# Expert outputs scattered by groups of three chunks without common tokens, into one tensor

### What is the reference?

```python
def _L1_ffn_ref(hidden_states, router_weight, expert_bias, w1, w2, sw1, sw2):
    E, K, H, F = (64, 6, 128, 64)
    B, S = (1, 256)
    T = B * S
    CAP = 2 * ((T * K + E - 1) // E)
    x = hidden_states.reshape(-1, h)
    scores = jax.nn.sigmoid(x @ router_weight.T)
    _, top_idx = jax.lax.top_k(scores + expert_bias[None, :], K)
    top_scores = jnp.take_along_axis(scores, top_idx, axis=1)
    probs = top_scores / (jnp.sum(top_scores, axis=-1, keepdims=True) + 1e-20)
    ...
    slot = jnp.where(valid, sorted_e * CAP + pos, E * CAP)
    xs = jnp.zeros((E * CAP + 1, h), x.dtype).at[slot].set(x[token_of])
    xs = xs[:-1].reshape(E, CAP, h)
    hmid = jax.nn.gelu(jnp.einsum('ech,ehf->ecf', xs, w1), approximate=True)
    y = jnp.einsum('ecf,efh->ech', hmid, w2).reshape(E * CAP, h)
    pair_w = jnp.where(valid, probs.reshape(-1)[order], 0.0)
    y_pair = y[jnp.minimum(slot, E * CAP - 1)] * pair_w[:, None]
    out = jnp.zeros((t, h), x.dtype).at[token_of].add(y_pair)
    shared = jax.nn.gelu(x @ sw1.T, approximate=True) @ sw2.T
    return (out + shared).reshape(b, s, h)

x = x + 0.5 * _L1_ffn_ref(...)
x = x + _L1_attn_ref(_layernorm(x, axis=-1), ...)
x = x + 0.5 * _L1_ffn_ref(...)
```

### What was edited?

- `combine` now adds up repeats over the three chunks of a group instead of within one chunk. `same` holds, for chunk j, the comparison with the chunks j and later (384, 256 and 128 columns: `FIRST_COL`, `WIDTH`); PE makes six products of 128x128 per group instead of three; `earlier` is 1152 wide instead of 384, and spare rows are 384 instead of 128. Both tiles use the space of `pick`.
- POOL waits once per group for the three scatters of the group before, and then issues the three scatters of a group without a wait between them, and after them the three gathers of the group three ahead. The gathers of the chunks 6 to 8 are issued ahead of the first scatter.
- The second tensor `x_odd_chunks` is gone, with its filling in f2, its loading and the adds in ca.
- The gathers of the first group are issued in turn 13 in one go (`GATHERED`), one gather in turn 14, two in turn 15.
- `gather_turn(0)` and its copy stand ahead of the last `shared_out`. PE then goes through the groups in another order: `expert_out(g)`, `gather_turn(g + 1)`, `expert_hidden(g + 1)`, `combine(g)`. ACT follows with `turned_copy`, `hidden_rows` and the copy `yc` in that order.

```diff
@@ load_part, part_tiles (ca)
-            for to, rows in zip((y, odd), source):
-                eng.dma_start(to[:, part(n)], rows.rearrange(RUNS, p=P)[:, part(n)]).then_inc(x_in[n], 16)
+            eng.dma_start(y[:, part(n)], source.rearrange(RUNS, p=P)[:, part(n)]).then_inc(x_in[n], 16)
...
             def part_tiles(n, tiles):
-                ts = slice(tiles[0], tiles[-1] + 1)
-                ch.step(nc.vector.tensor_tensor(y[:, ts], y[:, ts], odd[:, ts], ALU.add))
                 for j in tiles:
                     last = nc.vector.bn_stats(stats[:, j], y[:, j])
@@ moe_block
+        unused = pick[:].rearrange("p n e -> p (n e)")
+        same = unused[:, 0:12 * P].rearrange("p (u k) -> p u k", u=2)
+        earlier = unused[:, 12 * P:21 * P].rearrange("p (j k) -> p j k", j=3)
+        FIRST_COL, WIDTH = (0, 3 * P, 5 * P), (3 * P, 2 * P, P)
...
+        GATHERED = (range(3), range(3, 4), range(4, 6))
...
-            sp.dma_start(xo[TOK:TOK + PS, :], zero[:]).then_inc(S["pad_stored"], 16)
+            for j in range(3):
+                sp.dma_start(xo[TOK + P * j:TOK + P * j + P, :], zero[:]).then_inc(S["pad_stored"], 16)
@@ POOL
-                if k >= LISTED:
-                    for c in range(2 * (k - LISTED), 2 * (k - LISTED) + 2):
-                        gather(c)
+                for c in GATHERED[k - LISTED] if k >= LISTED else ():
+                    gather(c)
...
-            for c in range(NCH):
-                if c % 3 == 0:
-                    pool.wait_ge(S["sidx_ready"], c // 3 + 1)
-                    pool.wait_ge(S["c_sb"], c // 3 + 1)
-                if c >= SR:
-                    pool.wait_ge(scattered[c % SR], 16 * (c // SR))
-                nc.gpsimd.indirect_dma_start(out=sums[c % SR][:, :], ...
-                for ahead in range(*reach(c)):
-                    gather(ahead)
+            for c in range(6, 9):
+                gather(c)
+            for g in range(G8):
+                pool.wait_ge(S["sidx_ready"], g + 1)
+                pool.wait_ge(S["c_sb"], g + 1)
+                if g:
+                    pool.wait_ge(scattered[(g - 1) % 2], 48 * ((g + 1) // 2))
+                for c in range(3 * g, 3 * g + 3):
+                    nc.gpsimd.indirect_dma_start(out=xo[:, :], ...
+                        .then_inc(scattered[g % 2], 16)
+                if g + 3 < G8:
+                    for c in range(3 * g + 9, 3 * g + 12):
+                        gather(c)
@@ PE
+                if k == B:
+                    gather_turn(0)
                 if k:
                     shared_out(k - 1)
...
-                for j in range(3):
-                    last = nc.tensor.matmul(ps_o[g % 2][:, P * j:P * j + P], same[:, g % 2, j], ys[:, g % 2, j], start=True, stop=True)
+                for to in range(3):
+                    for j in range(to + 1):
+                        col = FIRST_COL[j] + P * (to - j)
+                        last = nc.tensor.matmul(ps_o[g % 2][:, P * to:P * to + P], same[:, g % 2, col:col + P], ys[:, g % 2, j],
+                                                start=j == 0, stop=j == to)
...
             pe.wait_ge(S["w_in"], 32)
+            expert_hidden(0)
             for g in range(G8):
-                gather_turn(g)
-                expert_hidden(g)
                 expert_out(g)
+                if g < G8 - 1:
+                    gather_turn(g + 1)
+                    expert_hidden(g + 1)
                 combine(g)
@@ DVE
-                nc.vector.tensor_tensor(same[:, u], tb[:, 3 * P * g:3 * P * g + 3 * P].rearrange("p (j k) -> p j k", j=3),
-                                        v[:, g].rearrange("p (j o) -> p j o", o=1).broadcast_to([P, 3, P]),
-                                        ALU.is_equal).then_inc(S["same_ready"], 1)
+                for j in range(3):
+                    last = nc.vector.tensor_tensor(same[:, u, FIRST_COL[j]:FIRST_COL[j] + WIDTH[j]], tb[:, 3 * P * g + P * j:3 * P * g + 3 * P],
+                                                   v[:, g, j:j + 1].broadcast_to([P, WIDTH[j]]), ALU.is_equal)
+                last.then_inc(S["same_ready"], 1)
                 dve.wait_ge(S["same_ready"], g + 1)
-                ch.step(nc.vector.tensor_tensor(earlier[:], same[:, u], later[:].broadcast_to([P, 3, P]), ALU.mult))
-                ch.step(nc.vector.tensor_reduce(dup[:, g], earlier[:], X_AX, ALU.max))
+                for j in range(3):
+                    last = nc.vector.tensor_tensor(earlier[:, j, 0:WIDTH[j]], same[:, u, FIRST_COL[j]:FIRST_COL[j] + WIDTH[j]],
+                                                   later[:, 0:WIDTH[j]], ALU.mult)
+                ch.step(last)
+                ch.step(nc.vector.tensor_reduce(dup[:, g], earlier, X_AX, ALU.max))
@@ macaron_block
-                routed_ffn(nc, "f2", y, x, a, b, logk, w, ident, iota, stats, lw, dots, cleared=mid2)
-                moe_block(nc, "m1", False, x, a, b, y, w, table, lists, mid, ident, stats, consts, lw["wqkv"], mid2)
-        stacked_attention(nc, "ca", False, y, a, b, w, image, ident, identb, stats, None, None, (mid[0:TOK, :], mid2[0:TOK, :]))
+                routed_ffn(nc, "f2", y, x, a, b, logk, w, ident, iota, stats, lw, dots)
+                moe_block(nc, "m1", False, x, a, b, y, w, table, lists, mid, ident, stats, consts, lw["wqkv"])
+        stacked_attention(nc, "ca", False, y, a, b, w, image, ident, identb, stats, None, None, mid[0:TOK, :])
```

More of the change, by code:

```diff
@@ L2104 @@
 EP = E // 2
-PS = P
+PS = 3 * P
 NCH = E * CAP // P
@@ L2110, with moe_block @@
 BIG = 1e30
-def moe_block(nc, tag, runs, x, scale_a, shift_b, turned, w, table, lists, xo, ident, stats, c, free=None, second=None):
+def moe_block(nc, tag, runs, x, scale_a, shift_b, turned, w, table, lists, xo, ident, stats, c, free=None):
     XR, OR, GR = 3, 3, 3
```

95 lines of the change are left out of this document (41 added, 54 removed).

### Where does the old version spend its time?

The page is one execution under the profiler, slowest core; times in us unless marked ns, Lnnn a source line. Parts: engine busy times, 40 slices in busy tenths (PEclk is TensorE's granted clock), DMA queues, the critical chain, the costliest instruction groups (busy, mean ns, idle before and its releaser), DMA issues. The chain is left out here.

```text
span 3127.7 us, 72866 instructions
## 1 busy us (share of the span) xinstructions
PE 2741.0 (88%) x24374; PEld 1829.6 (58%) x24374; DVE 2304.0 (74%) x6090; ACT 1826.1 (58%) x3759; POOL 1589.8 (51%) x1867
## 2 busy tenths in 40 slices
PE   7989998999599999999788999899987479998774
PEld 4777886777233333333377788677765235555652
DVE  5998775888488888888388877689874387775741
ACT  3777664555156666666477766455552257875521
POOL 1222323876446666665322232487655556562555
PEclk9999998999689999999899999999987579998875
DMA  4000000000233333322200000000054556653532
GB/s 113 1 0 1 0 1 1 1 0 0 74 83 82 72 76 82 83 74 52 69 1 0 1 1 1 1 1 0 0 145 94 136 154 146 146 143 74 146 92 31
DMA packets 164592, 170.04 MB, mean 54 GB/s; under 512 B 42145, under 2 KB 142369, under 8 KB 163361
## 3 DMA queue, kind: packets, MB, share of 16 engines
q1 hardware_dynamic: 154880, 158.50, 20.1%
q0 software_dynamic: 9216, 7.87, 1.9%
q10 hardware_dynamic: 288, 1.05, 0.1%
HBM read 87.43 MB, written 78.86 MB: 53 GB/s over the span
## 5 line engine op out<-in xcount | busy, mean ns | idle before, releaser
L1984 DVE CUSTOM_DVE_ANT_0 la_ps<-la_ps,la_tri 128x512 f32<-128x512 f32 (+3 forms) x1024 | 481.8, 514 | 99.1 <-PE la_ps L1509 91.0
L1786 ACT ACTIVATE la_prob<-la_ps 128x512 f32<-128x512 f32 x640 | 373.9, 602 | 249.2 <-PE la_ps L1520 242.3
L489 POOL TENSOR_TENSOR f2l_prob<-f2l_prob,f2l_rec 128x512 f32<-128x512 f32 x128 | 133.0, 1060 | 330.8 <-DVE f2l_rec L686 330.8
L489 POOL TENSOR_TENSOR f1l_prob<-f1l_prob,f1l_rec 128x512 f32<-128x512 f32 x128 | 133.1, 1060 | 326.7 <-DVE f1l_rec L686 326.7
L1509 PE MATMUL la_ps<-la_ks,la_qs 48*128 48x512 bf16 (+3 forms) x1024 | 259.3, 321 | 44.9 <-DVE la_mx L1984 29.0
L1376 POOL TENSOR_SCALAR_AFFINE_SELECT la_prob<-la_prob 128x512 f32<-128x512 f32 x256 | 159.3, 634 | 219.0 <-ACT la_prob L1786 218.7
L1520 PE MATMUL la_ps<-la_qs,la_ks 50*128 50x512 bf16 (+3 forms) x1024 | 244.4, 310 | 5.0 <-ACT la_prob L1786 2.0
L1982 DVE TENSOR_REDUCE ca_mx<-ca_ps 128x4 f32<-128x512 f32 x256 | 174.2, 687 | 84.7 <-PE ca_ps L1509 83.8
L1520 PEld LDWEIGHTS la_ps<-la_qs,la_ks 50*128 50x128 bf16 x1024 | 67.0, 94 | 235.2 <-ACT la_prob L1786 162.0
L1786 ACT ACTIVATE ca_prob<-ca_ps 128x512 f32<-128x512 f32 x256 | 152.1, 602 | 89.6 <-PE ca_ps L1520 89.5
L1552 PE MATMUL la_ps_o<-la_prob,la_v 128*32 128x512 f32 (+3 forms) x2048 | 202.4, 470 | 0.0
(11 more groups left out here) (543 smaller groups left out, 7996.5 us busy)
## 6 DMA issues: line engine op xcount, KB each, us to landing
stack_image<-la_parts SPq DMA_DIRECT2D x192, 128.0 KB, 2.4
stack_image<-ca_parts SPq DMA_DIRECT2D x192, 128.0 KB, 2.4
la_qs<-stack_image SPq DMA_DIRECT2D x64, 192.0 KB, 3.5
la_ks<-stack_image SPq DMA_DIRECT2D x64, 192.0 KB, 4.4
ca_qs<-stack_image SPq DMA_DIRECT2D x64, 192.0 KB, 3.5
ca_ks<-stack_image SPq DMA_DIRECT2D x64, 192.0 KB, 4.4
x_odd_chunks<-f2l_zero SPq DMA_DIRECT2D x5, 832.0 KB
gather_table<-fw_wqkv SPq DMA_DIRECT2D x16, 256.0 KB, 2.3
```

The costliest lines, as they stand in the source:

```text
L489: nc.gpsimd.tensor_tensor(pr[:, g], pr[:, g], rc[:, g].rearrange("p (h o) -> p h o", o=1).broadcast_to([P, PAIRS, P]), ALU.mult).then_inc( ...
L1786: nc.scalar.activation(prob[q % 2][:, n], ps2[n % 2][:], ACT.Exp, scale=SM).then_inc(S["p_sb"], 1)
L1984: last = nc.vector.tensor_tensor_reduce(bank[:, col:col + width], bank[:, col:col + width], tri[:, T - width:T], 1.0, -BIG, ALU.add, ALU.m ...
```

### What were the times without the change?

| what | value |
|---|---|
| median of 3 runs | 3121.19 us (3117.57 to 3141.45) |
| the profiled execution's own time | 3129.74 us |
| its span, first to last instruction | 3127.7 us |
| PE, DVE, ACT, POOL busy | 88%, 74%, 58%, 51% of the span |
| mean granted TensorE clock | 0.908 |
| m1, first to last scatter issue | 2393.0 to 2461.6 us |
| m2, first to last scatter issue | 3023.0 to 3119.2 us |

### Faster or slower?

Faster: a run takes 0.91% less time than it did.

The changed kernel takes 3100.41 us (median of 9 runs, 3088.79 to 3109.84) against 3127.61 us for the kernel before on the same chips (9 runs, 3117.57 to 3141.45): a ratio of 0.9909, 95% interval 0.9886 to 0.9933. That is 27 us faster; the prediction said 24 us faster and 3097 us.

The account below looks back on a forecast made before the run. Waits for scatter landings were taken to bound m2, POOL's issue m1. m1 6.6 us slower, m2 21.0 faster, ca 10 faster, pads 0.3: together 24.1 us faster, 3097 us, range 3080 to 3115.

Parts of the forecast that it names:

- The rounds: Scatter stages of m1 and m2: POOL's issue sets 9.54 us rounds, stretch 72.5 us; m2 27.0 us less, m1 0.6 more.
- POOL beside DVE: Scatter stages: scatters issued during DVE's wider comparisons run late; two hits per stage, 0.7 us.
- The first group: Start of m1's and m2's scatters: PE's wait for gathers delays the first scatter by 6 us per stage.
- The start of ca: ca without the second tensor's loads and adds: 2.9 us at the start, 6.7 between DVE's maxima, say 10 us faster.
- The zeros and the pads: f2's zero stores gain nothing; two more pad stores ahead of the first row store cost 0.3 us for both stages.
- The absolute time: Whole kernel: 24.1 us faster, 3105.6 us profiled; the median of the runs 8.55 lower, so 3097 us.
- (a): ca worth 20 us and each stage's first group losing 4, not 6: 38 us faster, 3083 us; chance 0.25.
- (b): Late gathers and comparisons make rounds 11 us instead of 9.5: only 6 us faster, 3115 us; chance 0.09.
- (c): A round's scatters into one tensor land one after another: 2 us slower, 52 if gathers queue too; chance 0.08.

Follow-up runs that it names:

- one_by_one: The changed kernel with every scatter waiting for the one before it and one gather behind each scatter; 3163.67 us, ratio 1.0132.
- two_gathers: The changed kernel without the gather of the third chunk of groups 3 to 7; 3091.2 us, ratio 0.9885.
- the second trace: The changed kernel run and profiled once more, unchanged; 3101.39 us.
- all_three: Changed kernel; group 0's transposes behind the last shared outputs, its sums ahead of group 1's transposes, group 2's gathers ahead of the last row-store wait; 3100.93 us.
- the second pair of traces: The kernel before and the changed kernel, both run and profiled once more, unchanged; 3133.1 and 3101.39 us, ratio 0.9884.
- turn_back: The changed kernel with group 0's transposes and ACT's copy of them behind the last shared outputs again; 3099.38 us.
- gathers_ahead: The changed kernel with the last two gathers of group 1 moved ahead of the residual of batch 15; 3097.21 us.
- sum_first: The changed kernel with the sums of group 0 and ACT's copy of them ahead of the transposes of group 1; 3096.69 us.

### Why was the prediction right, step by step?

**The rounds: right.** 9.54 us were taken; rounds 0 to 4 took 9.5 to 9.9 in both stages. Round 6 was to begin at 56.8 us by the loop through gather, transposes and sums, and began at 57.5 (57.2 in m1), after the wait for ACT that the loop makes; from round 4 to round 6 it was 18.7 us (18.6 in m1), 18.6 taken. Round 7 was at 65.4 (65.0), 64.7 taken. First issue to last landing was 72.4 us in m2 and 72.0 in m1; 72.5 was taken. one_by_one shows what m2 gained: a group waits for one landing instead of three. two_gathers shows that POOL's issue is the bound now.

**POOL beside DVE: small, as taken.** One scatter per stage was issued late, 1.89 and 1.85 us against 1.54 to 1.65, in the second trace two per stage (1.77 to 1.99); two were taken. A POOL instruction that reads whole rows is another matter: in all_three DVE's first comparisons stood beside two residuals,

```profile
3010.72 3.85 DVE L2562 TENSOR_TENSOR m_pick<-m_score,m_v 128x384 f32<-128x384 f32 x3 [9.00 <-DMA m_score<-expert_tokens]
...
3020.71 1.08 DVE L2562 TENSOR_TENSOR m_pick<-m_score,m_v 128x384 f32<-128x384 f32 x3
```

and took 3.85 us instead of 1.08, 2.8 more, the two residuals being 2.54 us. Beside the one residual that they meet in the changed kernel the same comparisons took 2.09 and 2.14 us, 1.0 to 1.1 more. The Trainium skill (SBUF — State Buffer, Who interferes with whom) says that a VectorE instruction with two SBUF inputs contends with a GpSimd instruction that reads SBUF; these rows agree, and DVE lost about the time for which POOL's instructions ran beside it. No run took the residuals away from there, so that this cause is read from what ran together and not tried. It was not on the path.

**The first group: right in mechanism, and in size with some luck.** 6 us late per stage were taken; it was 5.2 in m2 and 5.8 in m1, 6.0 and 5.7 in the second pair of traces. Each link of the chain was cut by itself (turn_back, gathers_ahead, sum_first), and each cut brought the first scatter 3.9 to 4.8 us nearer. Inside the chain some sizes were off and made up for one another. PE's wait for the first gathers ended 8.4 us behind residual 13 where 7.3 were taken, as the last of them landed some 4.4 us after its issue and not 3.3. The last gather of group 1 landed some 2.7 us after its issue, where 3.3 were taken. The last shared outputs took 3.05 us in m2 where 3.7 was taken for half clock (3.62 in m1 and in the second trace). By the expert outputs behind them the clock had risen (1.85 us; 3.08 in the earlier trace rows), which helped little, as the path went through group 1's gathers: in the second trace they took 3.07 us in both stages, and the first scatter came at 25.6 us in both.

**The start of ca: right in size.** 10 us were taken; the first pair of traces gives 9.1, the means above 9 to 10. Up to the first ca_prob, where all of the forecast terms lie, it is 8.1. The split was 2.9 at the start and 6.7 between the maxima, and of these 7.9 for adds and 1.7 for loads. The runs have 6.1 to 6.3 for the adds and 1.8 to 2.0 for the loads. At the start it was 2.4 us by the changed kernel's trace, whose first statistics begin 4.8 us after the load's issue, 7.2 before with the add ahead of them; the second pair gives 2.7. PE's first scores came 2.8 us nearer to the first load in the first pair and 4.4 in the second, so that up to there little more was gained, as taken:

```profile
2519.16 0.62 PE L1496 MATMUL ca_ps<-ca_ks,ca_qs 56*128 56x128 bf16 x8 [6.29 <-DMA ca_ks<-stack_image]
...
2538.09 0.60 PE L1496 MATMUL ca_ps<-ca_ks,ca_qs 56*128 56x128 bf16 x4 [1.26 <-DVE ca_mx L1967]
```

PE still waits for the image, and then still for DVE's maxima, with shorter waits than the earlier trace rows (1.26 us at most instead of 1.93). By the split above, the term for the adds between the maxima was some 2 us too large.

**The zeros and the pads: nothing that shows.** f2 took 0.1 us less in the changed kernel's trace. The pads cannot be seen apart.

**The absolute time.** The difference was 24.1 us by the prediction, 24.6 by the means of two traces each, 27 and 31 by the medians of the two sets of runs. The 3097 us lie 3.4 below the measured median, since the median of three runs from which they were counted, 3121.19, lay 6.4 below that of nine: this miss and the 3 us by which the gain was larger partly cancel, so that the closeness of the absolute time is in part luck. No stretch shows where the medians have the 3 to 7 us that the traces do not; the interval of the first set, 21 to 36 us, allows for them.

**The rivals.** (a) was ca worth 20 and a loss of 4 in the first group: neither occurred. (b) a round of 11 us: not seen. (c) scatters into one tensor that land after one another: out, by the 3.3 us at the median, 4.6 at most, of all 48 landings.

### What carries over to other kernels?

Scatters into one tensor need a wait only between sets that can name the same row; whatever is made disjoint by computing (here three more products and a longer comparison per group, on engines that had time) shares one wait for a landing. When a wait is moved ahead on an in-order engine, look at what stands behind it that others wait for: here a wait for gathers held up outputs, these a residual, this again gathers, and 5 to 6 us were lost in each stage, of which one line of order gives back some 4. Read a change of this size from fixed instructions in several traces, since the unchanged stretches wander by more than its parts are worth.

### What did the runs show of the hardware?

Accumulating indirect DMAs into one tensor, on disjoint rows and 1.9 us apart in issue, so that mostly two are in flight, landed in 3.3 us each at the median, 4.6 at most; before, 3.3 and 3.4. The windows of the two stages show PE's granted clock higher than before (columns: stretch, us, busy by engine, PEclk, DMA share, GB/s):

```profile
2396.00:2450.00 54.00, 34.46 (x265) 24.07 (x264) 29.93 (x84) 9.03 (x23) 43.78 (x33) 0.74 0.40 49
3026.00:3075.00 49.00, 30.34 (x245) 21.83 (x245) 28.12 (x78) 8.02 (x20) 39.69 (x31) 0.78 0.39 49
```

Before it was 0.50 in the same stretches, the lower of the two levels (1.2 and 2.4 GHz) throughout; 0.74 and 0.78 lie about halfway between the two. PE now does six products per group instead of three, in rounds of 9.5 us; with the same products in the rounds of some 12.5 us of one_by_one it was 0.65. That was not foreseen and gained nothing in the rounds with gathers, since POOL is the bound there. In ca the clock rose later than before in this trace (0.50 from 2551 to 2555 us and 0.99 behind it, before 0.86 from 2546 to 2550), and at other places in other traces of the same code: in the changed kernel's second trace some 8 us earlier behind m1's last scatter issue. Why it rose where it did was not tried.
